# A product of split f16 parts in place of an f32 product, a second low-half step on VectorE, and new orders of all parts

### What is the reference?

```python
def hypergraph_conv(x, adj, W, b):
    H = (adj != 0).astype(x.dtype)
    w = adj.reshape(N, -1)[:, :C]
    xw = jnp.einsum('ncd,hd->nch', x, W)
    ...   # Dn, Be: inverse degrees
    m = Be[:, :, None] * jnp.einsum('nce,nch->neh', H, xw)
    out = Dn[:, :, None] * jnp.einsum('nce,neh->nch', H, m)
    return out + b
h = jax.nn.relu(hypergraph_conv(x, adj, W1, b1))     # 512 x 512
h = layer_norm(h, gamma, beta)
y = hypergraph_conv(h, adj, W2, b2)                  # h @ W2^T: 512 x 512 by 512 x 256
return y + x
```

### Which lines change?

The product z is now made of split f16 parts. Task gt evicts the turned rows as a high half, scaled by 256, on ScalarE, and a new task gt on VectorE writes the low half; both lie in the bytes of rbuf. Gamma is multiplied into W2 once at the start; beta times W2 is computed once as a row of 256 numbers. Both are scaled and split into f16 with an eighth scale group. Each z tile is twelve f16 matmuls of 256 columns and a thirteenth that adds the row of beta times W2. The evictions of z scale back. The splitting of the weights on VectorE stands ahead of the first gt task, where it stood ahead of the first z task. The orders of all engines are new (the same strings in all kinds of parts; one kind is shown).

```diff
 ORDER = {
     "FA": {
-        "sp": ("JJJJXXTTFFFFTTTTTTTTTTTTTTOOBOO"),
-        "pool": ("KWKKKFWGFBWWBBBWBFWBWWFOOFOO"),
-        "act": ("VVEVEHVEEQEQJHQJEEEJHJEEHGHEFEQHEQZEQHFEFEFFBZZZFBBHEFEBEBHBBEBHBFBFEBFEBFEHEFHFFFFE"
-                "EHFEEFFBFHBBEFEFEFFHEHBBBBFOFFOFOFO"),
-        "dve": ("VMVMMVMMMVLQQMMQMMKFBKFBLFKBMMKBBBBBMLMBQMMFQQFFFFFFFFNMMLFBBMMFMBMBBBLFBBBMFFFBFFFF"
-                "FBMBMNMBLBBBBBBMMMFFLFMFMBBNFFMFFLFFFFFFFFFBNBBFBBFBBBFF"),
-        "pe": ("VVSVSVSQJQSQJSBKJKSJBKKBBPQSZQQSPFPPFSFFFZZZFBBSFBBSBBBPFSFFFPSBBPPBBPSFFPFFPSFFFFSB"
-                "BPFFFFBPBFFFFBBPPBPFBBFBFF"),
+        "sp": ("JJJXJXTTFFFFTTTTTTTTTTTTTTOOBOO"),
+        "pool": ("KWKKKGFWFWBWBBBWFBWBWWFOOFOO"),
+        "act": ("VVVEVEQEJHEQHJQEEJGHEJEEHEHQFEQEZHZQEEEFFHFEFBZZFBBHEFEBHEBBBBEHFBBFBFEFEBHEFEEFFFFH"
+                "EHEEFHFBFFEBBEFFEFFHEHBBBBFOFFOOFFO"),
+        "dve": ("VVMVMMMVQMMLQMMQKBMFKFFMKBBLMQKLBMBBMBQBMBMFQFFFFMFFFFLMNMFBBMMBFBMBBMLFBBFBMFFFFFBF"
+                "FNBMBMMLBBBBMFFFFBBBMMMFLFFFMNBBMFFFFLFFFFFFFFFNBBBFBBFBBFBF"),
+        "pe": ("VVVSVSQSJQSJQBKSJKSJBKQKBBPQSZZQSPFPFFFFSZZPFBBSFBBBSBBPFFSFFPPPBBSBSBPFFFFSPPFFFFPS"
+                "BBFFFFPBFFFBFBBPPBPFBBFBFF"),
     },
...
-        w2t = sb("w2t", [P, HD, D])
+        wback = sb("wback", [P, 8])
+        w2s = sb("w2s", [P, 2, HD, D], F16)
+        bw16 = sb("bw16", [P, D], F16)
+        tworows = sb("tworows", [P, P], F16)
...
+        gtp = rbuf[:].rearrange("p t n -> p (t n)").bitcast(F16).rearrange("p (t h c n) -> p t h c n", t=NT, h=HD, c=2)
...
+        w2full, w2g = [ot[:].rearrange("p c f n -> p (c f n)").bitcast(F32)[:, i * HD * D:(i + 1) * HD * D]
+                       .rearrange("p (h d) -> p h d", h=HD) for i in range(2)]
+        betarep = opiece[:].rearrange("p s c n -> p (s c n)").bitcast(F32)[:, 0:HD * P].rearrange("p (h n) -> p h n", h=HD)
+        bwfull = opiece[:].rearrange("p s c n -> p (s c n)").bitcast(F32)[:, HD * P:HD * P + D]
...
+            pool.memset(tworows[:], 0.0).then_inc(s_const, 1)
...
+            pool.memset(tworows[0:1, :], COL_SCALE).then_inc(s_const, 1)
+            pool.memset(tworows[32:33, :], COL_SCALE).then_inc(s_const, 1)
...
+                act.wait_ge(s_wload, 16 * 17)
+                act.wait_ge(s_wcopy, FD + HD)
+                for h in range(HD):
+                    act.activation(w2g[:, h, :], w2full[:, h, :], ACT.Copy, scale=gcol[:, h:h + 1]).then_inc(s_wgamma, 1)
                 for f in range(FD):
                     act.wait_ge(s_wvo, f + 1)
                     act.activation(wvofull[:, f, :], psS[f][:, 0:D], ACT.Copy).then_inc(s_wcopy, 1)
+                act.wait_ge(s_wvo, FD + 1)
+                act.activation(bwfull, psO[:, 0:D], ACT.Copy).then_inc(s_wcopy, 1)
...
+                act.activation(bw16[0:64, :], bwfull[0:64, :], ACT.Copy, scale=wscale[0:64, 7:8]).then_inc(s_whigh, 1)
+                for high, full, group in ((w2s[:, 0], w2g, 7), (wqks[:, 0], qkfull, 1), (wvs[:, 0], vfull, 1),
                                           (w3s[:, 0], w3full, 2), (wo[:, 0], wofull, 3), (wvo[:, 0], wvofull, 4),
                                           (wy[:, 0, :, 0:D], wfull, 5), (wy[:, 0, :, D:D + 1], wacol[:].unsqueeze(2), 6)):
-                    act.wait_ge(s_wscale, 15)
+                    act.wait_ge(s_wscale, 16)
                     act.activation(high, full, ACT.Copy, scale=wscale[:, group:group + 1]).then_inc(s_whigh, 1)
...
             def gt(b, h):
 
                 act.wait_ge(ready["gt"], b.nth(4, h + 1))
-                act.activation(rbuf[:, :, h * P:(h + 1) * P],
-                               bank_of(b, "gt", h).rearrange("p (t n) -> p t n", t=NT), ACT.Identity,
-                               bias=bcol[:, h:h + 1], scale=gcol[:, h:h + 1]).then_inc(by_act["gt"], 1)
+                act.activation(gtp[:, :, h, 0, :], bank_of(b, "gt", h).rearrange("p (t n) -> p t n", t=NT), ACT.Copy,
+                               scale=COL_SCALE).then_inc(by_act["gt"], 1)
 
             def z(b, t):
                 act.wait_ge(ready["z"], b.nth(4, t + 1))
-                act.activation(hz[:, t, 0:D], bank_of(b, "z", t)[:, 0:D], ACT.Copy).then_inc(by_act["z"], 1)
+                act.activation(hz[:, t, 0:D], bank_of(b, "z", t)[:, 0:D], ACT.Copy, scale=wback[:, 7:8]).then_inc(by_act["z"], 1)
...
+                dve.tensor_copy(betarep, bcol[:].unsqueeze(2).to_broadcast([P, HD, P])).then_inc(s_wbeta, 1)
...
+                dve.wait_ge(s_wcopy, FD + HD + 2 * FD + PAIRS + FD + 1)
+                dve.wait_ge(s_wgamma, HD)
+                for target, full in ((wmax[:, 0, 0:1], w1full), (wmax[:, 2, 0:1], w3full), (wmax[:, 4, 0:1], wvofull),
+                                     (wmax[:, 7, 0:1], w2g), (wmax[:, 7, 1:2], bwfull)):
                     dve.tensor_reduce(target, full, AXES[len(full.shape) - 1], ALU.max,
                                       apply_absolute_value=True).then_inc(s_wmax, 1)
-                dve.wait_ge(s_wmax, 8)
-                dve.tensor_tensor(wmax[:, 1, 0:1], wmax[:, 1, 0:1], wmax[:, 1, 1:2], ALU.max).then_inc(s_wmax, 1)
-                dve.wait_ge(s_wmax, 9)
-                for group in range(7):
+                dve.wait_ge(s_wmax, 10)
+                for group in (1, 7):
+                    dve.tensor_tensor(wmax[:, group, 0:1], wmax[:, group, 0:1], wmax[:, group, 1:2], ALU.max)\
+                        .then_inc(s_wmax, 1)
+                dve.wait_ge(s_wmax, 12)
+                for group in range(8):
...
             def weight_lows():
 
-                for n, (parts_, full, group) in enumerate(((wqks, qkfull, 1), (wvs, vfull, 1),
+                dve.wait_ge(s_whigh, 2)
+                dve.scalar_tensor_tensor(bw16[32:64, :], bwfull[32:64, :], wscale[32:64, 7:8], bw16[32:64, :], ALU.mult,
+                                         ALU.subtract).then_inc(s_wlow, 1)
+                for n, (parts_, full, group) in enumerate(((w2s, w2g, 7), (wqks, qkfull, 1), (wvs, vfull, 1),
                                                            (w3s, w3full, 2), (wo, wofull, 3), (wvo, wvofull, 4),
                                                            (wy[:, :, :, 0:D], wfull, 5),
                                                            (wy[:, :, :, D:D + 1], wacol[:].unsqueeze(2), 6))):
-                    dve.wait_ge(s_whigh, n + 2)
+                    dve.wait_ge(s_whigh, n + 3)
                     dve.scalar_tensor_tensor(parts_[:, 1], full, wscale[:, group:group + 1], parts_[:, 0], ALU.mult,
                                              ALU.subtract).then_inc(s_wlow, 1)
...
+                dve.wait_ge(s_wlow, 10)
...
+            def gt(b, h):
+                if h == 0 and not b.before().exists():
+                    weight_lows()
+                dve.wait_ge(by_act["gt"], b.nth(4, h + 1))
+                dve.scalar_tensor_tensor(gtp[:, :, h, 1, :], bank_of(b, "gt", h).rearrange("p (t n) -> p t n", t=NT), COL_SCALE,
+                                         gtp[:, :, h, 0, :], ALU.mult, ALU.subtract).then_inc(by_dve["gt"], 1)
+
             def z(b, t):
-                if t == 0 and not b.before().exists():
-                    weight_lows()
                 dve.wait_ge(by_act["z"], b.nth(4, t + 1))
-                dve.tensor_tensor(hz[:, t, D + 2:], bank_of(b, "z", t)[:, 0:D], hz[:, t, 0:D], ALU.subtract)\
+                dve.scalar_tensor_tensor(hz[:, t, D + 2:], bank_of(b, "z", t)[:, 0:D], wback[:, 7:8], hz[:, t, 0:D],
+                                         ALU.mult, ALU.subtract)\
                     .then_inc(by_dve["z"], 1)
...
+                pe.wait_ge(s_wbeta, 1)
+                for h in range(HD):
+                    last = pe.matmul(psO[:, 0:D], betarep[:, h, :], w2full[:, h, :], start=(h == 0), stop=(h == HD - 1))
+                last.then_inc(s_wvo, 1)
...
             def spread_maxima():
 
-                pe.wait_ge(s_wmax, 16)
-                for group in range(7):
+                pe.wait_ge(s_wmax, 20)
+                for group in range(8):
...
+                pe.wait_ge(by_dve["gt"], b.nth(4, 4))
+                if not b.before().exists():
+                    pe.wait_ge(s_wlow, 2)
                 out_ = claim(b, "F", "z", t)
-                for h in range(HD):
-                    last = pe.matmul(out_[:, 0:D], rbuf[:, t, h * P:(h + 1) * P], w2t[:, h, :],
-                                     start=(h == 0), stop=(h == HD - 1))
-                last.then_inc(ready["z"], 1)
+                for n, (i, j, h) in enumerate((i, j, h) for i, j in PASSES for h in range(HD)):
+                    pe.matmul(out_[:, 0:D], gtp[:, t, h, i, :], w2s[:, j, h, :], start=(n == 0), stop=False)
+                pe.matmul(out_[:, 0:D], tworows[:], bw16[:], start=False, stop=True).then_inc(ready["z"], 1)
```

More of the change, by code:

```diff
@@ L208, in gnn_kernel @@
         w3s = sb("w3s", [P, 2, FD, 2 * D], F16)
-        wmax = sb("wmax", [P, 7, 2])
-        wpow = sb("wpow", [P, 7])
-        wscale = sb("wscale", [P, 7])
```

(79 more changed lines are left out.)

### Where does the old version spend its time?

The page is one execution under the profiler, slowest core; times in us unless marked ns, Lnnn a source line. Parts: engine busy times, 40 slices in busy tenths (PEclk is TensorE's granted clock), DMA queues, the critical chain, the costliest instruction groups (busy, mean ns, idle before and its releaser), DMA issues.

```text
span 1957.8 us, 45907 instructions
## 1 busy us (share of the span) xinstructions
PE 1833.8 (94%) x16286; PEld 1257.3 (64%) x16286; DVE 1405.8 (72%) x3452; ACT 1474.6 (75%) x3001; POOL 788.7 (40%) x732
## 2 busy tenths in 40 slices
PE   3679999999999999999999999999999999999866
PEld 2436566676767666676766667676766667676554
DVE  3567776868687786868778686868778686876722
ACT  2467787879778787878869787987878787896822
POOL 1032443534354352535345353434435353534421
PEclk9779999999999999999999999999999999999988
DMA  5036756657575765657576665757566565655730
GB/s 138 30 60 110 150 95 126 112 105 141 98 151 95 142 107 126 111 93 161 95 147 99 130 105 103 148 98 147 95 144 104 116 125 90 156 96 107 119 74 11
DMA packets 706800, 218.41 MB, mean 112 GB/s; under 512 B 669456, under 2 KB 689552, under 8 KB 706576
## 3 DMA queue, kind: packets, MB, share of 16 engines
q1 hardware_dynamic: 706576, 215.49, 59.0%
HBM read 47.62 MB, written 8.39 MB: 29 GB/s over the span
## 4 chain that ended last, share of the span: by engine, by line
PE 69%; ACT 9%; issue 6%; DVE 5%; SPq 5%; DMA 4%; POOL 1%; ACTq 0%; DVEq 0%; POOLq 0%
PE bank L1175 19%; PE psS L1296 7%; PE psO L1314 7%; PE bank L1230 6%; PE bank L1376 5%; PE bank L1323 5%; PE bank L1332 4%; DMA pt<-pieces 3%; PE bank L1248 3%; PE bank L1361 2%; ACT rows L736 2%; SPq L467 2%; PE bank L1258 2%; PE bank L1239 1%; PE bank L1195 1%
## 5 line engine op out<-in xcount | busy, mean ns | idle before, releaser
L559 POOL TENSOR_TENSOR pieces<-rows,pieces 128x1024 f16<-128x1024 f32 x128 | 273.6, 2138 | 396.4 <-ACT pieces L749 396.4
L1006 DVE CUSTOM_DVE_ANT_0 rows<-psS,mbias,escale 128x512 f32<-128x512 f32 x512 | 371.6, 745 | 81.9 <-PE psS L1296 56.2
L736 ACT ACTIVATE rows<-rows,lowest 128x512 f32<-128x512 f32 x512 | 365.9, 719 | 67.0 <-DVE lowest L1006 66.8
L749 ACT ACTIVATE pieces<-rows 128x1024 f16<-128x1024 f32 x256 | 270.2, 1056 | 3.6 <-DMA pt<-pieces 2.1
L1314 PEld LDWEIGHTS psO<-vs,pt 128*128 128x128 f16 x6144 | 205.3, 98 | 51.9 <-DMA pt<-pieces 20.7
L1314 PE MATMUL psO<-vs,pt 128*128 128x64 f16 x6144 | 216.1, 194 | 16.9 <-DMA pt<-pieces 16.6
L1296 PE MATMUL psS<-qk 64*128 64x512 f16 x1536 | 212.4, 382 | 11.8 <-DVE lowest L1006 11.7
L1175 PE MATMUL bank<-cols,wqks 128*128 128x512 f16 x768 | 186.2, 387 | 3.0 <-DVE cols L991 3.0
L553 POOL TENSOR_TENSOR th<-th,adjb 128x512 f32<-128x512 f32 x64 | 82.1, 1283 | 202.5 <-ACT th L766 202.5
L1014 DVE TENSOR_TENSOR pieces<-rows,pieces 128x1024 f16<-128x1024 f32 x128 | 156.8, 1225 | 8.0 <-ACT pieces L749 8.0
L577 POOL TENSOR_TENSOR th<-th,adjb 128x512 f32<-128x512 f32 x64 | 85.7, 1351 | 144.6 <-ACT th L800 144.6
(11 more groups left out here) (178 smaller groups left out, 3997.3 us busy)
## 6 DMA issues: line engine op xcount, KB each, us to landing
rbuf<-in_adj_dram SPq DMA_DIRECT2D x16, 1024.0 KB, 6.1
adjb<-in_adj_dram SPq DMA_DIRECT2D x64, 256.0 KB, 3.6
xs<-in_x_dram SPq DMA_DIRECT2D x16, 512.0 KB, 8.2
pt<-pieces SPq DMA_TRANSPOSE x512, 3.3
out_dram<-hb SPq DMA_DIRECT2D x16, 512.0 KB, 3.0
mrow<-in_nodemask_dram SPq DMA_DIRECT2D x16, 64.0 KB, 7.9
th<-in_L_gnn_W_dram SPq DMA_DIRECT2D x2, 512.0 KB, 8.7
adjb<-in_L_gnn_W_qkv_dram SPq DMA_DIRECT2D x4, 256.0 KB, 5.1
```

Source lines behind the costliest of these rows:

```text
L559: pool.tensor_tensor(pieces[:, n % PIECE_SLOTS, 1], rows[:, n % ROW_SLOTS], pieces[:, n % PIECE_SLOTS, 0], ALU.subtract).then_inc(low_done ...
L736: act.activation(rows[:, slot, e, :], rows[:, slot, e, :], ACT.Exp, bias=lowest[:, slot, e:e + 1], scale=-1.0, accum_out=esum[:, p % 2, t, ...
L749: act.activation(pieces[:, n % PIECE_SLOTS, 0], rows[:, n % ROW_SLOTS], ACT.Copy).then_inc(high_done, 1)
L1006: dve.tensor_tensor_reduce(rows[:, slot, e, :], psS[b.nth(2 * PAIR_TILES, g) % 3][:], mbias[:, b.slot], escale[:, b.slot, k % NT:k % NT + ...
```

### How long did it take before?

| | |
|---|---|
| median of 3 runs | 1961.17 us (1961.09 to 1964.64) |
| the profiled execution's own time | 1959.52 us |
| its span in the trace | 1957.8 us |
| mean granted TensorE clock | 0.976 |
| TensorE busy | 1833.8 us, 94% |
| VectorE busy | 1405.8 us, 72% |
| ScalarE busy | 1474.6 us, 75% |
| GpSimd busy | 788.7 us, 40% |
| chain that ended last | TensorE 69%, ScalarE 9%, issue 6%, VectorE 5% |

### What happened to the run time?

Change in run time: -1.0%.

| | before | after |
|---|---|---|
| median | 1961.47 us (4 runs, 1961.09 to 1964.64) | 1942.53 us (4 runs, 1940.86 to 1947.27) |
| ratio | | 0.9899, 95% interval 0.9884 to 0.9915 |
| profiled execution's own time | 1959.52 us | 1940.86 us |
| span in the trace | 1957.8 us | 1939.0 us |
| TensorE busy | 1833.8 us | 1814.5 us |

The kernel became 1.0% faster, 18.9 us by the medians. The prediction said 12 us.

The account below looks back on a forecast made before the run. TensorE was taken to bound the kernel, busy 398.63 of 400 us in the steady parts. Product -20, VectorE step +2 and start +6 us summed to -12 us, so 1949 us, range 1940 to 1960.

Parts of the forecast that it names:

- The product's own saving: Product z: 116.9 us of f32 matmuls become 93 to 101 us of f16 ones, 16 to 24 us saved.
- The extra VectorE work hides: 64 new low halves, 44 us on VectorE, hide behind other streams: 0 to 4 us for all parts together.
- how the time could end on the other side: In 16 parts z waits right behind VectorE's late low halves, TensorE stands 1.5 us more each: 1973 us; slower 0.06.
- The setup: Start, a chain without cover: beta matmuls, copy, maxima, high halves of weights and the first low half add 6 us.
- the orders counted as nothing: Engine orders in all parts: no term in the sum, named only as a possible harm of 24 us.
- TensorE work comes off nearly whole: Steady parts: TensorE work that goes away comes off the time nearly whole, as long as new VectorE work hides.

### Why was the prediction right in direction and short in size?

**The main cause.** The kernel became 1.0% faster, 1961.47 to 1942.53 us, where 1949 us was forecast, and the gain has two halves. The new orders of all engines' tasks, put on the kernel before with its f32 product, took it to 0.9950 of its time (0.9934 to 0.9966). The f16 product on top of them takes it to 0.9899, and that half, about 10 us, is what the forecast of 12 us was about. Neither half is to be had from the product alone: with the orders of before, and VectorE's new step behind the last row maxima ahead of the product, it made the kernel slower, 1.0029 (1.0016 to 1.0041). The step stood in TensorE's way: cut to 4 of 128 columns, all else the same, it left 0.9941 (0.9919 to 0.9962).

Below, a part is the time from the first matmul of this product for one graph to that for the next, some 112 us, and a tile is 128 nodes, of which a graph has four.

**The product's own saving: right, with two sizes a little high.** The prediction said 16 to 24 us for the f32 product made of f16 passes, and took 20. It divided busy times by counts and so put an f32 matmul at 457 ns and an f16 one at 112 to 121 ns; by start times they are 432 and 109 ns, and in the difference the two errors nearly cancel. The traces show an f32 record every 216 ns, eight for each tile, and an f16 matmul every 109 ns, thirteen for each tile: 1.73 against 1.42 us, 1.2 us a graph, 20 us in 16 graphs. By what twelve steady parts spend on it up to the start of the next TensorE work, both with the new orders, the f32 product took 84.1 us and the f16 one 71.0 us, 1.09 us a graph and 17.5 us in all.

**The extra VectorE work hides: right, by grace of the orders.** The prediction counted 0 to 4 us for VectorE's 64 new low halves of 688 ns, as other work would keep TensorE busy meanwhile. They took 684 ns, 2.5 us a graph. With the step cut to 4 of 128 columns, which takes away 29 of its 40 us, all else as in the kernel after, the ratio was 0.9890 against 0.9899, and a part 110.78 against 110.84 us: no cost. With the orders of before the same cut was worth 0.9% (1.0029 to 0.9941). There, with the whole step, TensorE waited 17.2 us, in 14 waits, at the product for the low halves. Moving the step ahead of the row maxima cured that wait and gave 1.0043, since the maxima, and the scores behind them, then ran late: TensorE waited 28.5 us for maxima where it had waited 13.0 us. The prediction's picture of how the time could end on the other side, TensorE standing 1.5 us more in each part at the product, is just what the old orders do (1.52 us in the part shown by the trace); the new orders leave TensorE the scores and two piece products between the turns and the product, and VectorE only one row maximum between.

**The setup: right, as far as single executions tell.** The prediction said 6 us for the new steps at the start. The first product of queries and keys starts at 106.1 us with the new orders alone and at 112.1 us with the new product as well: 6.0 us, with the first graph's product itself, cheaper by then, inside it. Two other traced kernels with the same setup and the same orders, one with the short VectorE step and one with two passes, start it at 113.4 and 112.8 us, so it is 6 to 7 us by these traces. The new steps are the beta product (1.89 us), two maxima (1.21 and 0.41 us), and ScalarE's high halves of W2 (1.13 us) and of the beta row (0.49 us) ahead of the normalization.

**The step that failed: the orders counted as nothing.** The forecast added the product's saving (-20 us), VectorE's step (+2) and the setup (+6) and gave the reordering no term, though it said that the new orders could do harm. It was worth 0.5%, about 10 us by the timed runs; in the traces the kernel with the new orders alone is 6.8 us shorter (1957.8 to 1951.0 us), 5.0 us of it before the fourth graph's product and 4.7 us in the twelve steady parts, with 3.0 us given back behind them (one execution of each). With it the sum is about -18 for the product, 0 for the step, +6 for the setup and -7 to -10 for the orders, -19 to -22 us, where 18.9 was measured.

**What hid it.** TensorE's busy time was read as showing no room: 398.63 of 400 us. The kernel before, at 112.19 us a part, and the one with new orders alone, at 111.80, both show TensorE over 99% busy in the middle. A matmul's record is 273 ns long where the next starts 109 ns later, so short waits vanish in the overlap of busy time, and the few that show, such as 0.96 us for the turned attention pieces in one part, look like exceptions. The Trainium skill warns of this row in "Perfetto Trace Analysis", section Identifying the Most-Contended Engine: the occupancy of the matmul row is not a good measure of closeness to the roofline, because matmuls are pipelined. This case agrees that the row is no measure of the room that is left: TensorE "busy" 99.7% of the middle still held 0.4 us a part that an order could take away.

**TensorE work comes off nearly whole: right up to this point only.** With the new orders the product saved 1.09 us a part and the part became 111.80 - 110.84 = 0.96 us shorter. Leaving out a third of the new product's passes, 28 us of TensorE in all, gave about 10 us more in the timed runs and nothing in the traced steady parts: the commonest part lasts 110.49 us with two passes and 110.48 us with three. The 1.74 us of each part turned into waits. One chain runs from ScalarE's eviction of the turned rows (1.33 us) over its high pieces of the attention (1.09), GpSimd's low pieces (2.15) and the DMA's turn (3.78 us) back to TensorE, beside the product; TensorE waited 28.4 us for these pieces in the whole trace, against 11.1. Behind it stands a second one, through ScalarE and VectorE to the bank that the third tile of the following product by the incidence matrix needs: in most parts of both kernels that tile starts 9.99 us after the part's first matmul of the product. With three passes TensorE is only 0.06 us early there, so the new kernel stands where TensorE's work and ScalarE's and VectorE's are about equally long. That the steady part got the whole saving of the first step, 111.73 to 110.48 us for the commonest part, and nothing of the next, is a balance that the forecast did not work out.

**Still open.** How much each single move in the strings is worth wasn't tried. The kernel with two passes gained 5.6 us between the first and the fourth graph's product in the one traced execution, which leaves some 4 of its 10 us unplaced. The low halves were tried at two places in the old orders; another place may do better there.

### What carries over to other kernels?

When an operand is split into high and low halves to save matmul time, count the new hop (turn, high half, low half, product) against what TensorE has to do between the turn and the product; here the same f16 product made the kernel 0.3% slower with the old orders and 0.5% faster with the new ones. A busy TensorE doesn't prove that an order has nothing to give: compare the time from one part to the next, and look for the short waits on the same producer that come back in each part. Test the next gain before building it, by leaving a piece of the work out: the first 1.1 us of each part came off, the next 1.7 us turned into waits for the DMA and for VectorE.

### What did the runs show of the hardware?

**Evictions depend on how scale and bias are given.** On ScalarE the 128x512 eviction with gamma and beta as columns took 775 ns, that of the queries and keys with one column 680 ns, and the new one with a constant scale 601 ns:

```profile
L680 ACT ACTIVATE rbuf<-bank,bcol,gcol 128x512 f32<-128x512 f32 x64 | 46.7, 775 | 11.1 <-PE bank L1223 10.8
```

So folding gamma and beta into the weight made each of the four evictions 174 ns shorter, 0.7 us of the hop that the low halves lengthened. The 128x256 eviction of z, which got a column for its scale, went the other way, from 379 to 459 ns. The Trainium skill, in "ScalarE: Activation LUTs", section What ACT_TABLE_LOAD costs, gives about 93 ns for each such column operand; the steps here are 79, 95 and 80 ns, of the same size, though the 775 ns eviction also writes f32 where the others write f16. On VectorE the same is seen: 684 ns for the 128x512 low half with a constant scale, 745 ns for the one of the queries and keys with a column.

**TensorE's work by start times.** With 256 columns an f32 matmul took 432 ns (two records, 216 ns apart) and an f16 one 109 ns, while their records are 387 and 276 ns long on average. A record that long covers short waits: where one matmul of the kernel after started 0.17 us behind the one before it instead of 0.11, no wait is shown.
